# A depthwise-convolution attention kernel: a third ScalarE product for the largest q/k tile, a ring of three rows, and squares written over the row

## The diff under test

It does five things in stage 1. For k0 ScalarE makes a third product (tap 2), into the same second buffer as its second one, and a second adding DMA adds it; VectorE then begins k0 at tap 3, six taps instead of seven. The rows of k0, q0 and q_rest that are accumulated have a ring of three places instead of two; the first product is written straight into that place and VectorE accumulates in place, so the check that an old row has been used moves from VectorE's first tap to ScalarE's first product. The squares are written over the row itself, so the junk tiles are gone. q0 gets a second buffer of its own (in `ao_rest`), where it had shared that of k0. In even rows, `square("k0", r)` stands behind `take_pixels("k0", r, (2, 3))` instead of in front of `take_pairs(r, 1)`.

```diff
--- before.py
+++ after.py
@@ -68,7 +68,7 @@
 RING_OF = {v: k for k, v in USED_BY.items()} | {m: m for m in STAGE1}
 
 
-FIRST_ON_DVE = {m: 2 if m in STAGE1 else 1 for m in NAMES}
+FIRST_ON_DVE = {"k0": 3, "q0": 2, "q_rest": 2, "k_rest": 2, "v0": 1, "v_rest": 1}
 
 
 def tap_count(m, r, k):
@@ -205,9 +205,6 @@
         ao_main, ao_rest = sb("ao_main", [P, OWN, W]), sb("ao_rest", [P, OWN, W])
         result = sb("result", [P, 2, 6, W])
         second_mem = sb("second_mem", [P, 8, W])
-        junk_more = sb("junk_more", [P, 2, W])
-        junk_spare = logits_mem[:, 4 * W:6 * W].rearrange("p (s w) -> p s w", w=W)
-        junk = [ao_rest[:, s] for s in range(4)] + [junk_more[:, s] for s in range(2)] + [junk_spare[:, s] for s in range(2)]
 
         u_start = {m: PAD * sum(U_RING[n] * SLOTS[n] for n in STAGE1[:i]) for i, m in enumerate(STAGE1)}
         u = {m: u_mem[:, u_start[o]:u_start[o] + U_RING[o] * SLOTS[m] * PAD].rearrange("p (q s w) -> p q s w", q=U_RING[o], w=PAD)
@@ -216,19 +213,23 @@
         def two(first, n):
             return [conv_mem[:, first:first + n], conv_mem[:, first + n:first + 2 * n]]
 
-        conv = {"k0": two(0, 8), "q0": two(16, 4), "q_rest": two(24, 2), "k_rest": [conv_mem[:, 28:36]] * 2,
+        result_slots = result[:, :, :, :].rearrange("p q s w -> p (q s) w")
+        q_rest_mem = logits_mem[:, 0:4 * W].rearrange("p (s w) -> p s w", w=W)
+        third_row = {"k0": result_slots[:, 0:8], "q0": result_slots[:, 8:12], "q_rest": q_rest_mem[:, 0:2]}
+        conv = {"k0": two(0, 8) + [third_row["k0"]], "q0": two(16, 4) + [third_row["q0"]],
+                "q_rest": two(24, 2) + [third_row["q_rest"]], "k_rest": [conv_mem[:, 28:36]],
                 "v0": two(0, 8), "v_rest": two(16, 4)}
 
-
-
-        result_slots = result[:, :, :, :].rearrange("p q s w -> p (q s) w")
-        q_rest_products = logits_mem[:, 0:4 * W].rearrange("p (s w) -> p s w", w=W)
-        first_mem = {"k0": result_slots[:, 0:8], "q0": result_slots[:, 8:12], "q_rest": q_rest_products[:, 0:2],
-                     "v0": qk_mem[:, 2 * HEADS * W:].rearrange("p (s w) -> p s w", s=8), "v_rest": conv_mem[:, 32:36]}
-        second = {"k0": second_mem[:, :, :], "q0": second_mem[:, 0:4], "q_rest": q_rest_products[:, 2:4]}
+        def conv_row(m, r):
+            return conv[m][r % len(conv[m])]
+
+        first_mem = {"v0": qk_mem[:, 2 * HEADS * W:].rearrange("p (s w) -> p s w", s=8), "v_rest": conv_mem[:, 32:36]}
+        second = {"k0": second_mem[:, :, :], "q0": ao_rest[:, :, :], "q_rest": q_rest_mem[:, 2:4]}
 
         def first(m, r):
-            return first_mem[RING_OF[m] if r < 2 else m]
+            if m in STAGE1:
+                return conv_row(m, r)
+            return third_row[RING_OF[m]] if r < 2 else first_mem[m]
 
         k0_t = qk_mem[:, 0:2 * P * CHUNKS].rearrange("p (x c s) -> p x c s", x=2, s=CHUNKS)
         k_rest_t = [qk_mem[:, 2 * P * CHUNKS:2 * C * CHUNKS].rearrange("p (x c s) -> p x c s", x=2, s=CHUNKS),
@@ -268,9 +269,9 @@
         weights_scaled, bias_ready, pads_zeroed, diag_made = sem("weights_scaled"), sem("bias_ready"), sem("pads_zeroed"), sem("diag_made")
         x_loaded = [sem("x_loaded0"), sem("x_loaded1")]
         u_ready, u_evac = sem("u_ready"), sem("u_evac")
-        first_made = {m: sem(f"first_made_{m}") for m in first_mem}
-        second_made = {m: sem(f"second_made_{m}") for m in DVE_TILES}
-        second_added = {m: sem(f"second_added_{m}") for m in DVE_TILES}
+        first_made = {m: sem(f"first_made_{m}") for m in DVE_TILES + STAGE2}
+        more_made = {m: sem(f"more_made_{m}") for m in DVE_TILES}
+        more_added = {m: sem(f"more_added_{m}") for m in DVE_TILES}
         taps_done = {m: sem(f"taps_done_{m}") for m in NAMES}
         small_ready, small_evac = sem("small_ready"), sem("small_evac")
         squared = sem("squared")
@@ -294,6 +295,10 @@
             else:
                 squares += [("set1", r - 1), ("k0", r), ("q0", r), ("q_rest", r)]
         squared_at = {square: n + 1 for n, square in enumerate(squares)}
+
+        def products_added(m, r, k):
+
+            return (FIRST_ON_DVE[m] - 1) * r + k
 
         def used(engine, m, r):
 
@@ -420,11 +425,13 @@
 
         @block.gpsimd
         def _(pool):
-            def add_second(m, r):
+            def add_product(m, r, k):
 
                 pool.wait_ge(first_made[m], r + 1)
-                pool.wait_ge(second_made[m], r + 1)
-                pool.dma_start(first(m, r), second[m], accum_op=ALU.add).then_inc(second_added[m], DMA)
+                pool.wait_ge(more_made[m], products_added(m, r, k))
+                if k == 2:
+                    pool.wait_ge(more_added[m], DMA * products_added(m, r, 1))
+                pool.dma_start(first(m, r), second[m], accum_op=ALU.add).then_inc(more_added[m], DMA)
 
             def add_input(r):
 
@@ -436,7 +443,8 @@
 
             for r in range(ROWS1):
                 for m in DVE_TILES:
-                    add_second(m, r)
+                    add_product(m, r, 1)
+                add_product("k0", r, 2)
             for r in range(ROWS2 + 1):
                 for n in projected_in(r):
                     if n < ROWS2 - 1:
@@ -540,7 +548,7 @@
                             s, half = 4 * (j % 2) + a, j // 2
                         else:
                             s, half = a, j
-                        mm = pe.transpose(small_bank(f)[:, P * a:P * (a + 1)], conv[m][r % 2][:, s, P * half:P * (half + 1)], ident[:, :])
+                        mm = pe.transpose(small_bank(f)[:, P * a:P * (a + 1)], conv_row(m, r)[:, s, P * half:P * (half + 1)], ident[:, :])
                     mm.then_inc(small_ready, 1)
 
             def rest_to_pixels(r):
@@ -550,7 +558,7 @@
                 bank = small_bank(f).rearrange("p (x e l c) -> p x l e c", x=2, e=2, l=2)
                 for half in range(2):
                     for l in range(2):
-                        mm = pe.transpose(bank[:, half, l], conv["q_rest"][r % 2][:, l, P * half:P * (half + 1)], ident[:, :])
+                        mm = pe.transpose(bank[:, half, l], conv_row("q_rest", r)[:, l, P * half:P * (half + 1)], ident[:, :])
                 mm.then_inc(small_ready, 1)
 
             def pairs_to_pixels(r, e):
@@ -785,7 +793,7 @@
                     act.wait_ge(squared, n)
                 for s in slots:
                     slot = FIRST_SLOT[tile] + s
-                    ins = act.activation(junk[s], conv[tile][r % 2][:, s, :], ACT.Square,
+                    ins = act.activation(conv_row(tile, r)[:, s, :], conv_row(tile, r)[:, s, :], ACT.Square,
                                          accum_out=sq_part[:, slot, at:at + 1])
                 ins.then_inc(squared, 1)
 
@@ -796,30 +804,31 @@
                     act.wait_ge(scores_done, ROWS1)
                     act.wait_ge(small_ready, small_index["k_rest", ROWS1 - 2, 1, 1] + 1)
                     act.wait_ge(squared, squared_at["set1", ROWS1 - 2])
-                elif r or m in STAGE2:
-                    tile, step = (m, r - 1) if r else (RING_OF[m], ROWS1 - 1)
-                    act.wait_ge(taps_done[tile], tap_count(tile, step, FIRST_ON_DVE[tile]))
+                elif m in STAGE2 and r == 0:
+                    used(act, RING_OF[m], ROWS1 - 3)
+                elif m in STAGE2:
+                    act.wait_ge(taps_done[m], tap_count(m, r - 1, FIRST_ON_DVE[m]))
+                elif r >= 3:
+                    used(act, m, r - 3)
                 act.activation(first(m, r), u[m][:, g % 4, :, 0:W], ACT.Identity, scale=taps[:, i, 0:1]).then_inc(first_made[m], 1)
 
-            def second_tap(m, r):
+            def more_tap(m, r, k):
                 g, i = first_set(m) + r, NAMES.index(m)
-
-                before = {"k0": [("q0", r)], "q0": [("k0", r + 1)], "q_rest": [("q_rest", r)]}[m]
-                for tile, steps in before:
-                    if steps:
-                        act.wait_ge(second_added[tile], DMA * steps)
-                act.activation(second[m], u[m][:, g % 4, :, 1:1 + W], ACT.Identity, scale=taps[:, i, 1:2]).then_inc(second_made[m], 1)
+                n = products_added(m, r, k)
+                if n > 1:
+                    act.wait_ge(more_added[m], DMA * (n - 1))
+                act.activation(second[m], u[m][:, g % 4, :, k:k + W], ACT.Identity, scale=taps[:, i, k:k + 1]).then_inc(more_made[m], 1)
 
             def begin_products(tiles, r):
 
                 for m in tiles:
                     first_tap(m, r)
                     if m == "k0":
-                        second_tap(m, r)
+                        more_tap(m, r, 1)
 
             def end_products(tiles, r):
                 for m in tiles[1:]:
-                    second_tap(m, r)
+                    more_tap(m, r, 1)
 
             act.wait_ge(gn_dve, 3)
             act.activation(gn[:, 8:10], gn[:, 6:8], ACT.Sqrt).then_inc(gn_act, 1)
@@ -833,16 +842,17 @@
                 first_tap(m, 0)
                 taken = n
```

(23 more changed lines are left out.)

## The program it belongs to

```python
def _L0_conv_ref(x, qkv_w, dw_w, proj_w, temperature):        # x: (2, 192, 256, 256) f32
    qkv = jnp.einsum('oc,bchw->bohw', qkv_w, x)                # 1x1 conv, 192 -> 576 channels
    qkv = jax.lax.conv_general_dilated(qkv, dw_w, window_strides=(1, 1), padding='SAME',
                                       feature_group_count=3 * c, ...)   # depthwise 3x3
    q, k, v = jnp.split(qkv, 3, axis=1)
    q, k, v = (t.reshape(b, HEADS, c, -1) for t in (q, k, v))  # 8 heads, 192 x 8192 each
    q, k = _l2norm(q), _l2norm(k)
    attn = jnp.einsum('bhcn,bhdn->bhcd', q, k) * temperature
    attn = jax.nn.softmax(attn, axis=-1)
    out = jnp.einsum('bhcd,bhdn->bhcn', attn, v).reshape(b, c, h, w)
    return jnp.einsum('oc,bchw->bohw', proj_w, out)

x = x + _L0_conv_ref(_gn(x), ...)       # _gn: group norm over 32 groups
```

## Baseline

| | before |
|---|---|
| measured time, median of 3 | 1895.41 us (1891.32 to 1901.68) |
| the profiled execution | 1895.49 us, span of its slowest core 1893.7 us |
| TensorE matmul busy | 1422.7 us (75%) |
| VectorE busy | 1514.6 us (80%) |
| ScalarE busy | 1025.7 us (54%) |
| mean granted TensorE clock, core 7 | 0.939 |

### Its profile

One profiled execution on the slowest core, in us unless ns is written; L12 is line 12 of the kernel. 1 busy time (PEld: TensorE's weight loads), 2 busy tenths in 40 slices (PEclk: granted clock), 3 DMA queues, 4 the chain that ended last, 5 costly groups with the idle time before them and its releaser, 6 DMA issues.

```text
span 1893.7 us, 20700 instructions; the slowest of 8 cores (1869.4 to 1893.7 us)
## 1 busy us (share of the span) xinstructions
PE 1422.7 (75%) x7706; PEld 693.1 (37%) x7706; DVE 1514.6 (80%) x1189; ACT 1025.7 (54%) x2411; POOL 133.3 (7%) x145
## 2 busy tenths in 40 slices
PE   0003578888888888888888888888883788888896
PEld 0002124444344344344354444344440433333342
DVE  6775376788788788778878888788768999999990
ACT  0001347777676676676686686686763244333331
POOL 0000000000000000000000000000000011011111
PEclk9999799999999999999998999999996799999998
DMA  9996534443444444534544544544354699999998
GB/s 313 340 342 158 115 76 99 106 106 78 106 100 83 107 91 91 109 81 94 116 92 79 120 99 78 113 101 82 94 141 123 180 255 293 292 273 300 279 270 229
DMA packets 174436, 293.74 MB, mean 155 GB/s; under 512 B 10080, under 2 KB 151200, under 8 KB 165120
## 3 DMA queue, kind: packets, MB, share of 16 engines
q1 hardware_dynamic: 132144, 196.72, 37.8%
q0 software_dynamic: 26064, 70.53, 20.0%
q10 hardware_dynamic: 16128, 25.17, 4.1%
HBM read 183.32 MB, written 50.34 MB: 123 GB/s over the span
## 4 chain that ended last, share of the span: by engine, by line
ACT 26%; DMA 25%; PE 21%; DVE 19%; issue 8%; SPq 1%; ACTq 0%; POOL 0%; DVEq 0%; POOLq 0%
DVE conv_mem L1085 16%; DMA result<-second_mem 15%; PE psum L498 11%; DMA u_mem<-x_k 6%; ACT ao_rest L788 6%; PE psum L503 6%; ACT u_mem L734 5%; ACT second_mem L811 4%; ACT logits_mem L788 2%; ACT qk_mem L747 2%; DVE qk_mem L1000 2%; ACT result L802 2%; PE psum L543 1%; ACT junk_more L788 1%; DMA x_ring<-x_k 1%
## 5 line engine op out<-in xcount | busy, mean ns | idle before, releaser
L1085 DVE SCALAR_TENSOR_TENSOR conv_mem<-u_mem,taps,conv_mem 128x1024 f32<-128x1024 f32 (+2 forms) x814 | 1202.0, 1549 | 32.8 <-ACT u_mem L734 31.8
L498 PE MATMUL psum<-x_ring,w_main 128*128 128x512 f32 (+2 forms) x1512 | 446.1, 599 | 179.0 <-ACT u_mem L734 138.6
L734 ACT ACTIVATE u_mem<-psum,u_bias 128x512 f32<-128x512 f32 (+1 forms) x412 | 247.7, 657 | 335.9 <-PE psum L503 319.6
L1085 DVE SCALAR_TENSOR_TENSOR conv_mem<-u_mem,taps,result 128x2048 f32<-128x2048 f32 x68 | 123.5, 1817 | 216.9 <-ACT ao_rest L788 136.4
L498 PEld LDWEIGHTS psum<-x_ring,w_main 128*128 128x128 f32 (+2 forms) x1512 | 144.3, 154 | 384.2 <-issue 160.9
L503 PE MATMUL psum<-x_ring,w_rest 64*128 64x512 f32 (+2 forms) x1512 | 245.5, 600 | 0.0
L582 PE MATMUL psum<-qk_mem 128*96 128x192 f32 (+1 forms) x960 | 170.5, 338 | 18.5 <-ACT ao_main L760 18.5
L525 PE MATMUL psum<-u_mem,pair_diag 64*64 64x512 f32 x1536 | 172.2, 592 | 1.5 <-ACT u_mem L734 1.5
L582 PEld LDWEIGHTS psum<-qk_mem 128*96 128x96 f32 x960 | 158.4, 178 | 40.5 <-ACT ao_main L760 22.0
L788 ACT ACTIVATE ao_rest<-conv_mem 128x256 f32<-128x256 f32 x384 | 157.8, 442 | 1.5
L1000 DVE BATCH_NORM_STATS2 qk_mem<-u_mem 128x6 f32<-128x512 f32 x192 | 116.2, 679 | 40.9 <-DMA u_mem<-x_k 40.9
(11 more groups left out here) (109 smaller groups left out, 1124.0 us busy)
## 6 DMA issues: line engine op xcount, KB each, us to landing
u_mem<-x_k SPq DMA_DIRECT2D x23, 2048.0 KB, 19.7
x_ring<-x_k SPq DMA_DIRECT2D x34, 1024.0 KB, 10.2
result<-second_mem POOLq DMA_DIRECT2D x32, 1024.0 KB, 7.8
x_ring<-x_v SPq DMA_DIRECT2D x18, 1024.0 KB, 12.6
x_ring<-x_k SPq DMA_DIRECT2D x68, 256.0 KB, 10.9
result<-second_mem POOLq DMA_DIRECT2D x32, 512.0 KB, 4.7
v_rows<-conv_mem SPq DMA_DIRECT2D x16, 1024.0 KB, 10.8
a_rows<-conv_mem ACTq DMA_DIRECT2D x15, 768.0 KB, 11.4
```

The lines of the kernel that those rows point to most:

```text
L498: pe.matmul(to, w_main[:, c:c + width], x_ring[:, x_set % 2, s:s + 2 * chunks - 1:2, :], start=True, stop=False)
L734: ins = act.activation(rows, bank, ACT.Identity, bias=u_bias[:, i:i + 1])
L1085: dve.scalar_tensor_tensor(acc, u[m][:, (g + dy) % 4, :, dx:dx + W], taps[:, i, k:k + 1], before, ALU.mult, ALU.add).then_inc(taps_done[m], 1)
```

## On the chip

New time over old: 1.0173, so slower.

| | before | after |
|---|---|---|
| measured time, median of 4 | 1898.26 us (1895.41 us for the three above) | 1933.94 us |
| ratio, with its 95% interval | | 1.0173 (1.0111 to 1.0235): slower, by 1.1 to 2.4% |
| the profiled execution | 1895.49 us, span 1893.7 us | 1931.02 us, span 1928.6 us |
| VectorE busy | 1514.6 us | 1441.5 us |
| ScalarE busy | 1025.7 us | 1085.1 us |

A forecast was written before the change was run, and what follows sets the result against it. It took the fixed order coupling TensorE and ScalarE through a few PSUM banks as the bound, ScalarE's order being what counts. From 1895 us it took 42 for stage 1 and added 3 at stage 2: 1856 us, range 1822 to 1892.

The forecast's parts named there:

- VectorE is not the limit: Stage 1: VectorE, busy 159 of 200 us, runs a row or more ahead; removing its tap or waits gains little directly.
- The gains from the buffer of its own and from the moved squares: ScalarE, per two rows: q0's own buffer removes 3.9 us of stalls; k0 squares behind pairs and transposes gain about 2.8 us.
- The price of the third product: ScalarE's two more k0 products per two rows, 2.09 us each, little hidden behind TensorE: 4.2 us at most.
- 2.5 to 3 us: Stage 1: net gain forecast per two rows, 16 times, about 42 us in all.
- The lead of VectorE at the turn: Where stage 2 begins: some of VectorE's lead over TensorE is lost once, giving 3 us back.
- the lead of 15 us: Stage 1: the late third product and its DMA shrink VectorE's lead by some 10 us, leaving about 15 us.
- The way to the other side: Stage 1: TensorE fully delayed in both rows, stalls return as waits, VectorE late: plus 1.5 us a row, 1925 us; slower 0.11.

## Review

### Why the prediction was wrong

**The main cause of the measured outcome.** The third product of k0, at the place in ScalarE's order where it was put, costs 3.16 us a row, 35.84 against 32.68 us. Without it, and with all else of the change, the kernel is 4.0% faster than the one before (ratio 0.9604), with it 1.7% slower (1.0173). It is its place and not its work: with the same product moved to where ScalarE idled for TensorE, the rows go at 32.68 us again and the kernel is 3.3% faster than before (0.9671). It stood behind the q0 transposes that ScalarE evacuates and ahead of squares, at a point where TensorE soon needs a PSUM bank back. So TensorE waited 1.83 us in an even row, where it had not waited without the product, and 2.98 instead of 1.09 us in an odd one. Behind these waits it ran part of its matmuls at a lower rate: the q k scores of the even row took 8.06 instead of 5.57 us, and a fill of the odd row (matmuls of the 1x1 convolution of a later row) 4.64 instead of 3.01 us. Of the 3.16 us a row, 1.4 us are added idle time of TensorE and 1.8 us are matmuls that take longer, by the means of eight cores. The granted clock from 400 to 1200 us was 0.93 with the product, 0.99 without it and 0.99 with it moved, a mean between the levels of 2.4 GHz (1.00) and 1.2 GHz; it was 0.68 over the slow scores, 0.62 over the slow fill and 1.00 five microseconds later. That the place of the product is the cause is shown by moving it. That the added waits are what lowers the clock is read from the traces and was not tested apart from the product. The Trainium skill, "TensorE: Matmul & The Clock Gate", section "A second HAM failure mode: psum-queue depth-cycling", tells of a kernel in which frequent short idle times between groups of matmuls made the clock swing between its two levels, while the median matmul still ran at the full one. The trace agrees: the same group of 16 matmuls took 2.89 us behind the wait and 1.92 us five microseconds later.

**VectorE is not the limit: right.** It had 73 us of work taken away and the kernel became slower. With the third product left out and its seventh tap given back to it, it was busy 718 of 800 us and the kernel was 4% faster than before. In the change it waited up to 15.9 us for an adding DMA of k0, but with both DMAs in place and only ScalarE's product cut to one element, the ratio was 0.9607, against 0.9604 without product and DMA.

**The gains from the buffer of its own and from the moved squares: the direction right, the size too large.** The prediction added 3.9 us for the stalls on the shared buffer and 2.8 us for the moved squares, 6.7 us in two rows. Measured, all parts but the third product bring 34.98 - 32.68 = 2.3 us a row, 4.6 us in two; with nothing changed but the place of the squares it was 1.75 us. The two terms were read from one trace as if they could be added. They hang together: the squares had covered TensorE's pair convolution, and with the stall ahead of them gone and the squares moved, ScalarE reaches the pairs early and idles 4.13 us there, which was nowhere in the sum. Nor was it in the sum that part of the gain is clock: only about 1.5 of the 2.3 us a row are idle time of TensorE, and the other 0.8 us are shorter matmuls (the scores of an even row took 7.25 us in 10 of 11 rows of the slowest core before, and 5.57 us in 11 of 12 without the product). The buffer of its own was not tried alone.

**The price of the third product: the step that failed.** It was put at 4.2 us at most in two rows, its own 2.09 us twice, as an upper bound. It cost 6.3 us. As idle time of TensorE the bound held: 2.8 us in two rows. The other 3.5 us are matmuls that take longer, at a lower granted clock, and for them the sum had no term. With half of the product in its place the price was 1.0 us a row, of which 0.7 us was idle time and 0.3 us matmuls; the other half cost 2.15 us a row, 0.7 us and 1.5 us. The trace of the kernel before showed slow matmuls too, and they were not read. Its fill behind the 2.80 us wait took 3.12 us where the like fill took 1.98, the scores behind it took 7.25 us, and the granted clock was 0.96:

```profile
797.90 3.12 PE L498 MATMUL psum<-x_ring,w_main 128*128 128x512 f32 x4
...
810.26 7.25 PE L582 MATMUL psum<-qk_mem 128*96 128x192 f32 x36 [1.23 <-ACT ao_main L760]
...
852.46 1.98 PE L498 MATMUL psum<-x_ring,w_main 128*128 128x512 f32 x4 [0.83 <-DMA x_ring<-x_k]
```

Gain 4.6, price 6.3: 1.7 us lost in two rows where 2.5 to 3 us were to be won.

**The lead of VectorE at the turn: near in number, by luck.** The prediction gave 3 us back where stage 2 begins, for VectorE's smaller lead. The turn took 4.1 us longer (97.6 against 93.5 us), but not for that reason: it took 97.5 us with the product and no second adding DMA, and 91.5 us with both DMAs and no product. It is the product again. The same holds for rows 2 to 6: 148.2 us in the change, 148.6 without the second DMA, 136.9 without the product. What the second DMA costs is some 5.5 us, once, between the first products of rows 0 and 2 (89.1 against 83.6 us with the product, 87.2 against 81.8 us without), and the prediction had nothing there. No run measured the lead of 15 us that it said would be left. Of the 35 us by which the mean core is longer, the last 5, in stage 2, stay open.

The way to the other side that the prediction named had TensorE delayed in both rows, the removed stalls coming back as waits, and VectorE late behind two DMAs: 1.5 us a row more, 1925 us. The first was so, the last was not in the steady rows, and it had no term for the clock. That 1925 lies near the measured 1934 us is partly luck: 1.5 us in each of 32 rows would be 48 us and 1943, and the steady rows lost 0.86 us each.

### What to carry to other kernels

When two engines go through one fixed order and hand each other PSUM banks, the price of a new instruction is not its duration but what it does to the waits at its place: the same 2 us cost nothing in the steady rows where the engine had been idle for its partner, and 3.16 us a row where the partner soon needed a bank back. So look up the idle times of the engine that takes the work on, put the work there, and read the matmul durations behind each wait of TensorE before an added wait is priced at its own length. Savings read from one trace as separate stalls of one coupled chain are not to be added; the next wait in the chain takes part of them.

### What the runs showed of the hardware that was not expected

- Behind short waits of TensorE its matmuls often ran slower. With the third product 16 matmuls of 128x512 took 2.8 to 3.5 us behind a wait of 2.98 us in every odd row read, at a granted clock of 0.62 in the one shown. With half of it they took 1.92 us in 7 of 12 rows and up to 3.46 us in the others, behind one and the same wait of 2.13 us. Behind 1.09 us they took 1.92 us.
- A second adding DMA of 1 MB a row within SBUF, with the mean busy share of the DMA engines up from 0.50 to 0.65, cost nothing in the steady rows: 32.49 us a row with it, 32.68 us without. At the start of the stage it cost some 5.5 us once.
- Under the change all eight cores fell into one pace, 35.81 to 35.84 us a row, where the kernel before spread from 34.30 to 35.62 us. In the change the scores ran slow in every even row read, on every core (7.5 to 8.1 us); before, they took 7.25 us in 10 of 11 rows of the slowest core and in 3 of 10 to 6 of 9 rows of the others, and 5.57 us in the rest.
